# Grouped attention on one core: the value products of a key tile placed behind its second pair of maxima

## What was changed

In `main` of TensorE's program the call of `weigh` moves behind the second pair of `maxima` of the same key tile, and so directly ahead of the tile's extras. The other engines' programs stay as they are.

```diff
                 if items:
                     maxima(*nx, items[0], base)
                 scores(b, g, kt, 1, masked)
+                if items:
+                    maxima(*nx, items[2], base)
                 if kt > 0:
                     weigh(b, g, kt - 1)
                 elif g > 0 or not first:
                     weigh(*before(b, g), KT - 1)
-                if items:
-                    maxima(*nx, items[2], base)
                 for name in extras(g, kt, first, last):
                     extra(name, b, g, base, last)
```

## The computation

```python
def _gqa_forward(hidden_state, encoder_hidden_state, encoder_attention_mask, Wq, bq, ...):
    q = hidden_state @ Wq + bq
    k = encoder_hidden_state @ Wk + bk
    v = encoder_hidden_state @ Wv + bv
    q = q.reshape(b, l, KVH, GROUPS, HD).transpose(0, 2, 3, 1, 4)
    k = k.reshape(b, s, KVH, HD).transpose(0, 2, 1, 3)
    v = v.reshape(b, s, KVH, HD).transpose(0, 2, 1, 3)
    scale = 1.0 / jnp.sqrt(jnp.asarray(HD, q.dtype))
    scores = jnp.einsum('bkgld,bksd->bkgls', q, k) * scale
    scores = scores + encoder_attention_mask[:, :, None, :, :]
    attn = jax.nn.softmax(scores, axis=-1)
    out = jnp.einsum('bkgls,bksd->bkgld', attn, v)
    out = out.transpose(0, 3, 1, 2, 4).reshape(b, l, H)
    out = out @ Wo + bo
    x = out + hidden_state
    ...
    return (x - mu) * jax.lax.rsqrt(var + EPS) * gamma + beta
```

## Baseline

| | |
|---|---|
| time, median of 3 runs | 4927.68 us (4922.2 to 4927.93) |
| the profiled execution: time, span | 4932.09 us, 4930.4 us |
| TensorE (PE) busy, of the span | 3985.6 us, 81% |
| VectorE (DVE) busy | 3336.2 us, 68% |
| ScalarE (ACT) busy | 1511.0 us, 31% |
| reductions of the maxima (L2356, VectorE) | 1024, 658.6 us busy |
| products of the maxima (L2136, TensorE) | 1024, first start 2622.4, last start 3688.5 us |
| value products (L2170, TensorE) | 2048, first start 2668.3, last start 3722.9 us |
| granted TensorE clock in the profiled execution | 0.915 of full speed |

### One profiled run, no edit

The page is one execution under the profiler, slowest core; times in us unless marked ns, Lnnn a source line. Parts: engine busy times, 40 slices in busy tenths (PEclk is TensorE's granted clock), DMA queues, the critical chain, the costliest instruction groups (busy, mean ns, idle before and its releaser), DMA issues. The chain is left out here.

```text
span 4930.4 us, 53834 instructions
## 1 busy us (share of the span) xinstructions
PE 3985.6 (81%) x16610; PEld 1794.6 (36%) x16610; DVE 3336.2 (68%) x4187; ACT 1511.0 (31%) x2168; POOL 1754.0 (36%) x1151
## 2 busy tenths in 40 slices
PE   6998989689977778776765998988986777777668
PEld 2333333267732222221542333333332222222236
DVE  4767676343248888887655777676773888888854
ACT  1323332321112222221312545454452222222232
POOL 1655665510024545453530000000000554545544
PEclk8999999899989999998887999999998998999879
DMA  3111111100020000001033231313201000000000
GB/s 125 50 36 62 34 50 37 69 13 0 1 77 23 16 15 15 15 23 52 17 118 56 54 77 40 74 29 82 50 12 70 23 15 19 19 15 15 15 35 26
DMA packets 73979, 193.96 MB, mean 39 GB/s; under 512 B 11888, under 2 KB 34160, under 8 KB 67440
## 3 DMA queue, kind: packets, MB, share of 16 engines
q1 hardware_dynamic: 69680, 165.57, 12.1%
q0 software_dynamic: 4032, 25.17, 1.5%
HBM read 147.05 MB, written 42.99 MB: 39 GB/s over the span
## 5 line engine op out<-in xcount | busy, mean ns | idle before, releaser
L2356 DVE TENSOR_REDUCE gq_mx<-gq_dve_bank 128x1 f32<-128x512 f32 x1024 | 658.6, 686 | 137.2 <-PE gq_dve_bank L2136 103.1
L2531 ACT ACTIVATE gq_probs<-gq_score 128x1024 f32<-128x1024 f32 x512 | 506.6, 1023 | 507.2 <-PE gq_score L2154 504.7
L1530 POOL TENSOR_TENSOR at_total<-at_total,at_probs 128x1024 f32<-128x1024 f32 x192 | 449.6, 2375 | 68.6 <-ACT at_probs L1490 68.6
L663 POOL TENSOR_TENSOR L1tm_states<-L1tm_states,L1tm_r 128x512 f32<-128x512 f32 x256 | 332.2, 1300 | 324.4 <-DVE L1tm_states L397 323.4
L663 POOL TENSOR_TENSOR L3tm_states<-L3tm_states,L3tm_r 128x512 f32<-128x512 f32 x256 | 332.2, 1300 | 324.3 <-DVE L3tm_states L397 323.2
L1490 ACT ACTIVATE at_probs<-at_score 128x1024 f32<-128x1024 f32 x256 | 250.8, 1022 | 589.6 <-PE at_score L1202 539.3
L2136 PE MATMUL gq_dve_bank<-gq_k_st,gq_q_st 48*128 48x512 f32 x1024 | 258.0, 500 | 125.9 <-DVE gq_mx L2356 98.2
L1371 DVE TENSOR_REDUCE at_mx<-at_dve_bank 128x1 f32<-128x512 f32 x512 | 316.2, 682 | 46.9 <-PE at_dve_bank L1185 44.9
L397 DVE TENSOR_TENSOR_SCAN L3tm_states<-L3tm_w,L3tm_states,L3tm_kv_bank 128x512 f32<-128x512 f32 x256 | 324.9, 1269 | 4.0 <-ACT L3tm_w L568 3.9
L397 DVE TENSOR_TENSOR_SCAN L1tm_states<-L1tm_w,L1tm_states,L1tm_kv_bank 128x512 f32<-128x512 f32 x256 | 324.8, 1269 | 4.0 <-ACT L1tm_w L568 3.9
L2040 POOL CAST gq_q_hi<-gq_qf 128x512 fp32r<-128x512 f32 x16 | 9.8, 610 | 820.1 <-DVEq L2343 820.1
(11 more groups left out here) (402 smaller groups left out, 7933.0 us busy)
## 6 DMA issues: line engine op xcount, KB each, us to landing
at_k_st<-k_parts SPq DMA_DIRECT2D x48, 256.0 KB, 4.5
gq_q_st<-q_parts SPq DMA_DIRECT2D x96, 128.0 KB, 4.3
at_ctxT<-context SPq DMA_DIRECT2D x4, 2048.0 KB, 7.4
k_parts<-at_k_part SPq DMA_DIRECT2D x16, 512.0 KB, 2.6
L1tm_v_st<-v_parts SPq DMA_DIRECT2D x16, 512.0 KB, 3.4
L1cm_mask_b<-L_mask SPq DMA_DIRECT2D x4, 2048.0 KB, 7.2
gq_ctxT<-context POOLq DMA_DIRECT2D x4, 2048.0 KB, 9.5
gq_mask<-L_mask POOLq DMA_DIRECT2D x16, 512.0 KB, 5.3
```

Of the source, the lines that this page charges most:

```text
L663: nc.gpsimd.tensor_tensor(at, at, r[:, ft % 2], ALU.mult).then_inc(rs_done, 1)
L1530: nc.gpsimd.tensor_tensor(heads, probs[unit][:] if kt == 1 else heads, probs[i % 4][:], ALU.add)\
L2356: nc.vector.tensor_reduce(mx[:, h, qt, half:half + 1], full(base)[:], AX_X, ALU.max).then_inc(dve_free, 1)
L2531: nc.scalar.activation(probs[i % 4][:], score[unit][:], ACT.Exp).then_inc(score_free, 1)
```

## Forecast, written ahead of the run

The prediction took the three-bank ring, in which TensorE and VectorE drive each other, as the bound. Losses of 58 and 28 us less 6 us gained gave 80 us more, about 5008 us, between 4968 and 5035.

## Timing with the edit

New time over old: 1.0276, so slower.

The kernel after takes 5069.78 us, the median of 4 runs (5049.68 to 5072.99), beside 4927.81 us for the kernel before (4922.2 to 4937.06): a ratio of 1.0276, 95% interval 1.0252 to 1.0299. The forecast direction was right, but the time lies above the range. The profiled execution has a span of 5070.4 us.

What follows compares the result with a forecast made beforehand.

Steps and rivals of the forecast that it cites:

- Plain tiles keep their period: In tiles without an extra, the two intervals between pairs of maxima swap, 1.28 and 1.65 us, and the period stays 2.93 us.
- The prediction's way to a faster kernel: In 80 plain tiles VectorE's gap of about 0.3 us closes and extras hide: about 4900 us; chance of faster 0.07.
- Tiles with a turn, the shortest extra, gain 0.2 us: The 30 or so tiles with a turn may gain 0.2 us each, 6 us back.
- Tiles with a projection lose 0.6 us: Tiles with a projection go from 4.34 to 4.97 us, as value products and projection then share one interval.
- The forecast of the interval with value products and projection: From second pair to next first pair in a projection tile: 2.69 + 1.0 = 3.7 us after the change.
- The interval behind: From first to second pair in a projection tile after the change: idle waiting of 1.28 us.
- This term: About 96 tiles with projections, queries, keys, values or means lose 0.6 us each, 58 us together.
- the spread: Tiles with a spread, among some 62 with sums or a spread, lose an estimated 0.45 us each; all 62 lose 28 us.
- the sums: Tiles with sums, counted in the same 62 tiles and 28 us, lose an estimated 0.45 us each.
- The schedule's sum of 80 us: Over all tiles, the losses less the gain of tiles with a turn make the kernel 80 us slower.
- No term for the clock: The prediction gave no time to a lower granted clock of TensorE; its terms are all changes of the tiles' intervals.

## Review

### Why the prediction was right in direction and short by nearly half in size

The main cause of the 142 us lost is that value products and extras were put into the same interval of the three-bank ring. TensorE may start a pair of maxima only once VectorE has freed a bank. A tile has two intervals, from its first pair to its second and from there to the first pair of the next tile. Before, one of them held the value products (1.0 us) and the other the extra, so TensorE had work in both while VectorE reduced. After, one interval holds both, VectorE runs dry in it, and in the other TensorE waits. The runs show it directly: with the new order in plain tiles alone the kernel took 4947 us (ratio to the kernel before 1.0032), with it in tiles with an extra alone 5066 us (1.0272, as much as the whole change), and with the extras moved into the interval that the value products had left 4947 us (1.0042). About 100 of the 142 us are this schedule at full clock, and about 40 us a lower clock of TensorE that came with it.

- **Plain tiles keep their period: right.** 2.93 us was forecast; the median at full clock is 2.94 us before and 2.95 us after, with the two intervals exchanged. The prediction's way to a faster kernel, that the earlier second pair closes VectorE's gap in plain tiles, didn't come: VectorE idles 0.38 us in the median plain tile before and 0.37 us after. The program has 69 such tiles, not 80.
- **Tiles with a turn, the shortest extra, gain 0.2 us: right.** The median fell from 3.54 to 3.29 us.
- **Tiles with a projection lose 0.6 us: right in kind, too small.** They lose 0.87 us, 4.24 to 5.11 us. The forecast of the interval with value products and projection held (3.7 forecast, 3.68 measured). Two other terms were off. The interval behind was taken as the bare wait of a plain tile, 1.28 us, but VectorE first empties the projection's bank, 0.69 us, and it took 1.43 us. And the interval behind a projection before was not the 1.65 us of a plain tile but 1.56 us. Queries (0.87 us) and values (0.93 us), forecast at the same 0.6 us, lose as much or a little more. This term was put at 58 us for 96 tiles; the 77 tiles with projections, queries or values come to some 67 us by themselves. For the spread 0.45 us was estimated and 0.71 us measured; for the sums 0.45 and 0.39 us.
- **The schedule's sum of 80 us: 20 us short.** With each tile taken at what its kind takes at full clock, the loop grew by 99.7 us, from 1013.7 to 1113.4 us.
- **No term for the clock: the step that failed most.** The loop's time at half clock rose from 77 to 197 us, and what the loop takes beyond its sum at full clock grew by 38.6 us. Tiles at half clock in one of two traces of the kernel after, and at full clock in the other, put the price at 0.35 us for each us at half clock, about 42 us for 120 us. The prediction took all durations from a stretch at full clock and let TensorE stand still for longer without asking what that does to the clock. 99.7 and 38.6 us make up the 138.3 us by which the loop grew; the median of the whole kernel grew by 142 us. A kernel that did score products of the second unit twice in each tile with an extra, work added inside the new waits, took 5043 us beside 5074 us for the kernel after on the same chip, with ratios to the kernel before of 1.0245 (1.0226 to 1.0264) and 1.0290 (1.0276 to 1.0304); its loop had 119 us at half clock instead of 182. That work in the waits brings time back shows that the clock has a part in the loss; how large a part rests on the two estimates, 38.6 and 42 us.

In the kernel after, 25 stretches at half clock begin inside the loop. Shortly before 14 of them TensorE had stood still for 1.6 to 6.1 us at one go; before the other 11 no single wait was longer than a microsecond. In the kernel before, 10 begin inside the loop, 7 of them at waits of 1.4 to 5.5 us and 3 with none above 0.7 us. The Trainium skill, "TensorE: Matmul & The Clock Gate", section "A second HAM failure mode: psum-queue depth-cycling", says that frequent short idling between groups of products, as the kernel cycles through PSUM banks, makes the clock swing between its two levels; the trace agrees for the stretches with short waits alone, 3 before and 11 after, and the others stand at longer waits.

The Trainium skill, "TensorE: Matmul & The Clock Gate", section "HAM oscillation — how this bites in real kernels", takes half of the throttled time as the cost. By that estimate 120 us more at half clock would cost 60 us; the traces give about 40 us, and the measurement decides. One reason shows in the rows of the kernel after: the wait for VectorE ahead of a second pair was 0.35 us at half clock, and 0.54 us in a plain tile at full clock, so slower products in part only fill a wait.

What sets off a single stretch at half clock stays open: the records show when it begins and ends, not why, and a wait of 1.65 us at 2851 us of the kernel after brought none.

### What to carry to other kernels

In a ring that two engines drive in turn, look at each interval between two uses of the ring by itself: work of the first engine costs little as long as the second engine needs the time anyway, so here two independent pieces belonged into different intervals, not into one. When an order is changed, sum the intervals by kind of tile, with the second engine's other work on the ring in the wait behind it. And where a change makes TensorE stand still in many short waits, look at the granted clock too: here it added about 40 us to the 100 us of the schedule, and a run with harmless products in the waits took back some 30 us.

### What the runs showed of the hardware

Here a kernel that does more work was faster. Some 350 products of 50 rows by 512 columns more, made only to keep TensorE at work, took the kernel from 5073.65 to 5043.09 us, as the loop's time at half clock fell from 182 to 119 us. A microsecond at half clock cost 0.35 us in the 25 tiles that can be compared with themselves. At half clock a group of value products took 1.93 us instead of 1.07 us and the spread 1.93 instead of 1.06 us.
